# Interleaving the space stage's work on VectorE and moving its normalisations and sums to two other engines

**Profile.** How to read it: one execution, slowest core, us unless ns; L and a number is a source line. 1 busy time by engine, 2 the same in 40 slices (tenths; PEclk the granted TensorE clock), 3 DMA queues, 4 the chain that set the end, 5 groups by cost and what they waited for, 6 DMA issues and landing times.

```text
span 514.1 us, 12669 instructions
## 1 busy us (share of the span) xinstructions
PE 403.1 (78%) x3397; PEld 345.3 (67%) x3397; DVE 374.7 (73%) x1565; ACT 223.2 (43%) x624; POOL 182.1 (35%) x235
## 2 busy tenths in 40 slices
PE   0499899999999974199999917888887259999950
PEld 0277687787777863099999914666675149999940
DVE  3447888798888845558898845888876628889844
ACT  1546466375474513057777601111110037777720
POOL 4699301130330305324554520143333504455440
PEclk9979999999999976579999965555655559999985
DMA  7960000000000001212222150000000212222218
GB/s 161 299 158 2 1 1 5 19 23 3 22 17 8 22 1 42 70 52 63 77 67 72 51 152 27 6 28 28 24 23 21 71 43 69 61 72 72 67 39 239
DMA packets 41050, 29.31 MB, mean 57 GB/s; under 512 B 5936, under 2 KB 37456, under 8 KB 41008
## 3 DMA queue, kind: packets, MB, share of 16 engines
q1 hardware_dynamic: 30336, 16.66, 12.9%
q0 software_dynamic: 4544, 9.38, 5.1%
q10 hardware_dynamic: 6128, 2.76, 2.0%
HBM read 16.23 MB, written 12.55 MB: 56 GB/s over the span
## 4 chain that ended last, share of the span: by engine, by line
PE 55%; DVE 22%; issue 9%; ACT 6%; DMA 5%; POOL 1%; DVEq 0%; ACTq 0%; SPq 0%; POOLq 0%
PE banks L1508 14%; PE banks L1518 13%; PE banks L1693 2%; PE banks L1692 2%; PE banks L898 2%; PE banks L1691 2%; PE banks L1500 2%; DMA x_rows<-in_L_attn_a_x_dram 2%; DMA results<-expert_results 2%; PE banks L1708 2%; PE banks L814 1%; PE banks L1694 1%; ACT q_t L1237 1%; PE banks L1709 1%; DVE at_xn L1022 1%
## 5 line engine op out<-in xcount | busy, mean ns | idle before, releaser
L660 POOL DMA_INDIRECT expert_inputs<-ro_rows,ro_slots x64 | 63.5, 993 | 205.0 <-DVE ro_slots L654 190.4
L1487 POOL DMA_INDIRECT expert_results<-ex_y,ex_to x78 | 75.6, 970 | 98.3 <-DVE ex_y L1564 87.9
L1508 PE MATMUL banks<-ex_x_t,ex_w_of_tile 128*128 128x128 f32 x624 | 86.5, 284 | 1.4 <-ACT ex_x_t L1595 1.4
L1518 PE MATMUL banks<-ex_w_of_tile,ex_h 128*128 128x128 f32 x624 | 83.3, 277 | 1.1 <-DVE ex_y_raw L1561 0.7
L1508 PEld LDWEIGHTS banks<-ex_x_t,ex_w_of_tile 128*128 128x128 f32 x624 | 79.2, 199 | 2.8 <-ACT ex_x_t L1595 2.8
L1518 PEld LDWEIGHTS banks<-ex_w_of_tile,ex_h 128*128 128x128 f32 x624 | 76.7, 194 | 1.5 <-issue 1.4
L1599 ACT COPY ex_w_of_tile<-w 128x512 f32 x78 | 48.2, 619 | 15.6 <-DVE plan L709 15.6
L1545 DVE TENSOR_SCALAR ex_h<-banks,b 128x128 f32<-128x128 f32 x156 | 46.7, 340 | 8.2 <-PE banks L1508 8.0
L1607 ACT ACTIVATE ex_h<-banks,b 128x128 f32<-128x128 f32 x156 | 48.3, 360 | 2.3 <-PE banks L1508 2.3
L1595 ACT COPY ex_x_t<-banks 128x128 f32<-128x128 f32 x78 | 20.7, 265 | 53.6 <-PE banks L1500 53.6
L1500 PE MATMUL banks<-const,ex_x_in 128*128 128x128 f32 x78 | 22.2, 285 | 23.5 <-issue 12.0
(11 more groups left out here) (256 smaller groups left out, 879.7 us busy)
## 6 DMA issues: line engine op xcount, KB each, us to landing
ex_x_in<-expert_inputs SPq DMA_DIRECT2D x78, 65.0 KB
w<-in_L_ffn_W_dram SPq DMA_DIRECT2D x1, 2048.0 KB, 9.0
w<-in_L_ffn_W_dram SPq DMA_DIRECT2D x8, 256.0 KB, 7.2
results<-expert_results SPq DMA_DIRECT2D x6, 256.0 KB, 4.2
expert_results<-ex_y,ex_to POOLq DMA_INDIRECT x78
expert_inputs<-zero_rows SPq DMA_DIRECT2D x2, 520.0 KB, 9.6
expert_inputs<-ro_rows,ro_slots POOLq DMA_INDIRECT x64, 2.4
results<-expert_results SPq DMA_DIRECT2D x2, 512.0 KB, 6.3
```

The source lines that it names most:

```text
L660: self.nc.gpsimd.indirect_dma_start(rows_out[:, :], bass.IndirectOffsetOnAxis(ap=self.slots[n.par][:, 2 * u + k:2 * u + k + 1], axis=0), s ...
L1487: nc.gpsimd.indirect_dma_start(rows_out[:, :], bass.IndirectOffsetOnAxis(ap=to[j][:], axis=0), y[j][:], None).then_inc(stored[j], 16)
L1508: mm = pe.matmul(h_ps[j % 2][f // 2][:, P * (f % 2):P * (f % 2) + P], w1[j % GROUP][:, P * f:P * f + P], x_t[j % 2][:], start=True, stop=True)
L1518: mm = pe.matmul(y_ps[j % 2][:, 0:D], h[j % 2][:, f, :], w2[j][:, D * f:D * f + D], start=(f == 0), stop=(f == FB - 1))
```

**Old kernel.**

- median of 3 runs: 515.18 us (514.96 to 516.79)
- the profiled execution: time, span: 516.13 us, 514.1 us
- busy of the span: TensorE (PE), DVE, ScalarE (ACT), POOL: 78%, 73%, 43%, 35%
- chain that ended last: PE, DVE, issue, ACT: 55%, 22%, 9%, 6%
- space stage, from its first sum to the end of its plan: 303.74 to 411.8 us
- end of each pair (L1794): first, second, last: 317.91, 328.96, 397.02 us

**Computes.**

```python
def _L0_ffn_ref(x, router_w, router_b, W1, b1, W2, b2):
    ...
    logits = jnp.einsum('bsd,de->bse', x, router_w) + router_b
    topk_scores, topk_idx = jax.lax.top_k(logits, TOP_K)          # 2 of 8
    topk_gates = jax.nn.softmax(topk_scores, axis=-1)
    ...  # h = relu(x @ W1[e] + b1[e]); sum over the chosen e of gate * (h @ W2[e] + b2[e])

def _reference_tuple_inner(x, ...):                               # attention b: the space stage
    dt = jnp.exp(log_dt)
    mag = jnp.exp(-jnp.exp(log_Lam_real) * dt)
    Lbar_r = mag * jnp.cos(Lam_imag * dt)
    Lbar_i = mag * jnp.sin(Lam_imag * dt)
    Bu_r = jnp.einsum('blh,nh->bln', x, dt * B_real)
    Bu_i = jnp.einsum('blh,nh->bln', x, dt * B_imag)
    def step(carry, bu):
        sr, si = carry
        bur, bui = bu
        nr = Lbar_r * sr - Lbar_i * si + bur
        ni = Lbar_r * si + Lbar_i * sr + bui
        return ((nr, ni), (nr, ni))
    ...
    y = jnp.einsum('lbn,hn->blh', SR, C_real) - jnp.einsum('lbn,hn->blh', SI, C_imag) + D * x
    out = y @ W_out.T + b_out

x = L0_attn_a_x                                                   # [2, 1024, 128] float32
x = x + _L0_attn_a_ref(_layernorm(x), ...)                        # gated slot attention
x = x + _L0_ffn_ref(_layernorm(x), ...)
x = x + _L0_attn_b_ref(_layernorm(x), ...)
x = x + _L0_ffn_ref(_layernorm(x), ...)                           # same weights as the first
```

**Change tried.** The change acts on the space stage and on the parts of the router that both routing stages share.

- DVE: the steps of the pairs are no longer done one pair after the other. One step of pair n's recurrence, one of the norm of pair n-1, one of the choice of pair n-2 and the statistics of pair n+2 take turns.
- The choice of pair n-2, and with it the ranks and slots of the same pair, are in one body; before, the choice was that of pair n-1 and the slots those of n-2.
- Both normalisations of x are done by ACT as scale times x plus a shift, with the shift computed from the negated mean, which DVE writes in an added small instruction for each norm.
- The sum of the two results and the sum with x are done by POOL, except for the first two pairs. POOL also adds the output bias to x; the product with a row of ones that did this on PE is gone.
- Two router steps are gone, in the first routing too: the conversion of the indices to float, and the copy of the gates to the rows.
- The projection in has two banks and is issued one pair ahead; the projection out is split in a part from the input, issued early, and a part from the states. The router's transposes and logits get banks of their own in this stage.

```diff
+def scalar_shift(nc, act, ln, shifted, count):
+
+
+    for u in range(2):
+        ins = nc.scalar.activation(ln.shift[:, u:u + 1], ln.minus_mean[:, u:u + 1], ACT.Copy, scale=ln.rstd[:, u:u + 1])
+    ins.then_inc(shifted, 1)
+    wait(act, shifted, count)
...
+    def scalar_normed(self, act, n):
+        nc, s, ln = self.nc, self.s, self.ln
+        wait(act, s.rstd, n.k + 1)
+        scalar_shift(nc, act, ln, s.shift, n.n + 1)
+        wait(act, self.scattered(n.par), n.k_half * 64)
+        for u in range(2):
+            nc.scalar.activation(self.rows[n.par][:, u, :, 0:D],
+                                 chunk_rows(self.m, n, u).unsqueeze(1).to_broadcast([P, 2, D]),
+                                 ACT.Identity, bias=ln.shift[:, u:u + 1], scale=ln.rstd[:, u:u + 1])
+        ids = self.m.c["ids"][:, bass.ds(n.n * 4, 4)].rearrange("p (u k) -> p u k", u=2)
+        nc.scalar.copy(self.rows[n.par][:, :, :, D], ids).then_inc(s.xn, 1)
...
         wait(dve, s.index, (n.k + 1) * 2)
-        nc.vector.tensor_copy(self.index_f[:], self.index[:, :, 0:2]).then_inc(s.index_f, 1)
-        wait(dve, s.index_f, n.k + 1)
-        nc.vector.tensor_tensor(self.picks[:].rearrange("p u k e -> p (u k) e"),
-                                m.c["experts"].unsqueeze(1).to_broadcast([P, 4, E]),
-                                self.index_f[:].rearrange("p u k -> p (u k)").unsqueeze(2).to_broadcast([P, 4, E]),
+        nc.vector.tensor_tensor(self.picks[:],
+                                m.c["experts"].unsqueeze(1).unsqueeze(1).to_broadcast([P, 2, 2, E]),
+                                self.index[:, :, 0:2].unsqueeze(3).to_broadcast([P, 2, 2, E]),
                                 ALU.is_equal).then_inc(s.picks, 1)
...
+    def gate(self, n, k):
+        return self.rows[n.par][:, :, k, D + 1]
+
+    def gate_first(self, dve, n):
+        wait(dve, self.s.gate_sum, n.k + 1)
+        self.nc.vector.reciprocal(self.gate(n, 0), self.gate_sum[:]).then_inc(self.s.gate1, 1)
+
+    def gate_second(self, dve, n):
+        wait(dve, self.s.gate1, n.k + 1)
+        self.nc.vector.tensor_tensor(self.gate(n, 1), self.gate(n, 0), self.e_margin[:], ALU.mult).then_inc(self.s.gates, 1)
...
+    def sums_of_results(eng, unit, n):
+
+
+        if n.n < 2:
+            eng.wait_ge(arrived[n.n], 32)
+        elif n.n == 2:
+            for later in arrived[2:]:
...
+        first, second = (m.results[:, choice, bass.ds(n.n * 2, 2), :] for choice in range(2))
+        unit.tensor_tensor(second, first, second, ALU.add).then_inc(s.both, 1)
+        wait(eng, s.both, n.n + 1)
+        x = m.x[:, bass.ds(n.n * 2 * D, 2 * D)]
+        unit.tensor_tensor(x, second.rearrange("p u d -> p (u d)"), x, ALU.add).then_inc(s.sum, 1)
+
+    def with_bias(n):
+        return m.results[:, 0, bass.ds(n.n * 2, 2), :]
...
     def tensor(pe):
-        def out(n):
+        def out_of_input(n):
             wait(pe, s.x3, n.n)
+            for u in range(2):
+                pe.matmul(out_ps[:, D * u:D * u + D], x_t[n.par][:, u, :], m.out_x[:], start=(u == 0), stop=False,
+                          skip_group_check=True)
+
+        def out_of_states(n):
+            wait(pe, s.back_cos, n.n + 1)
+            for u in range(2):
+                pe.matmul(out_ps[:, D * u:D * u + D], back_cos[:, u].rearrange("s b t -> s (b t)"), m.out_cos[:],
+                          start=False, stop=False, skip_group_check=True)
             wait(pe, s.back_sin, n.n + 1)
             for u in range(2):
-                to = out_ps[:, D * u:D * u + D]
-                pe.matmul(to, x_t[n.par][:, u, :], m.out_x[:], start=True, stop=False)
-                pe.matmul(to, m.c["ones"][0:1, :], m.b_out[0:1, :], start=False, stop=False)
-                pe.matmul(to, back_cos[:, u].rearrange("s b t -> s (b t)"), m.out_cos[:], start=False, stop=False)
-                mm = pe.matmul(to, back_sin[:, u].rearrange("s b t -> s (b t)"), m.out_sin[:], start=False, stop=True)
+                mm = pe.matmul(out_ps[:, D * u:D * u + D], back_sin[:, u].rearrange("s b t -> s (b t)"), m.out_sin[:],
+                               start=False, stop=True, skip_group_check=True)
             mm.then_inc(s.out_ps, 1)
...
         def body(n):
-            if not is_first(n):
-                out(n.step(-1))
-            x_transposed(n)
-            if not is_first(n) and not is_first(n.step(-1)):
-                r.tensor_ranks(pe, n.step(-2))
-            into(n)
+            if not is_last(n):
+                x_transposed(n.step(1))
+            out_of_input(n)
+            if not is_last(n):
+                into(n.step(1))
             if not is_first(n):
                 r.tensor_transposed(pe, n.step(-1))
+            if n.n >= 2:
+                r.tensor_ranks(pe, n.step(-2))
+            out_of_states(n)
+            if not is_first(n):
                 r.tensor_logits(pe, n.step(-1))
 
+        x_transposed(FIRST2)
+        into(FIRST2)
         over_pairs(body, NPAIR)
-        out(LAST2)
+        r.tensor_transposed(pe, LAST2)
         r.tensor_ranks(pe, LAST2.step(-1))
-        r.tensor(pe, LAST2)
+        r.tensor_logits(pe, LAST2)
+        r.tensor_ranks(pe, LAST2)
...
         def end(n):
             wait(dve, s.out_ps, n.n + 1)
+            wait(dve, s.with_bias, n.n + 1)
             x = m.x[:, bass.ds(n.n * 2 * D, 2 * D)]
-            nc.vector.tensor_tensor(x, out_ps[:, 0:256], x, ALU.add).then_inc(s.x3, 1)
+            nc.vector.tensor_tensor(x, out_ps[:, 0:256], with_bias(n).rearrange("p u d -> p (u d)"),
+                                    ALU.add).then_inc(s.x3, 1)
 
         def body(n):
-            if not is_last(n):
-                residual(n.step(1))
+            last, chosen = n.step(-1), n.step(-2)
             if not is_first(n):
-                end(n.step(-1))
-                r.vector_norm(dve, n.step(-1), s.x3)
+                end(last)
+            turn_cos(n)
             if not is_first(n):
-                if not is_first(n.step(-1)):
-                    r.vector_place(dve, n.step(-2))
-                r.vector_normed(dve, n.step(-1))
-            recur(n)
-            if not is_last(n):
-                normed(n.step(1))
+                r.norm_stats(dve, last, s.x3)
+            turn_sin(n)
             if not is_first(n):
-                r.vector_choose(dve, n.step(-1))
+                r.norm_moments(dve, last)
+            if n.n >= 2:
+                r.add_bias(dve, chosen)
+            turn(n)
+            if not is_first(n):
+                r.norm_ends(dve, last)
+            if n.n >= 2:
+                r.find_tops(dve, chosen)
+            scan(n, 0)
+            if n.n >= 2:
+                r.find_indices(dve, chosen)
+                r.subtract_tops(dve, chosen)
+            scan(n, 1)
+            if n.n >= 2:
+                r.pick(dve, chosen)
+            turn_back(n, m.cos, back_cos, s.back_cos)
+            if n.n >= 2:
+                r.mark(dve, chosen)
+            turn_back(n, m.sin, back_sin, s.back_sin)
+            if n.n >= 2:
+                r.mark_both(dve, chosen)
+                r.gate_total(dve, chosen)
+            if n.n + 2 < NPAIR:
+                input_stats(n.step(2))
+            if n.n >= 2:
+                r.gate_first(dve, chosen)
+            if n.n + 2 < NPAIR:
+                input_moments(n.step(2))
+            if n.n >= 2:
+                r.gate_second(dve, chosen)
+                r.vector_ranks(dve, chosen)
+            if n.n + 2 < NPAIR:
+                input_ends(n.step(2))
+            if n.n >= 2:
+                r.vector_slots(dve, chosen)
...
+        r.vector_logits(dve, LAST2.step(-1))
+        r.vector_marks(dve, LAST2.step(-1))
+        end(LAST2)
+        r.norm_stats(dve, LAST2, s.x3)
+        r.vector_gates(dve, LAST2.step(-1))
+        r.norm_moments(dve, LAST2)
+        r.norm_ends(dve, LAST2)
...
+        def normed(n):
+            wait(act, s.rstd, n.n + 1)
+            scalar_shift(nc, act, ln, s.shift, n.n + 1)
+            wait(act, s.x_t_ps, n.n)
+            for u in range(2):
+                ins = nc.scalar.activation(xn[:, u, :], chunk_rows(m, n, u), ACT.Identity,
+                                           bias=ln.shift[:, u:u + 1], scale=ln.rstd[:, u:u + 1])
+            ins.then_inc(s.xn, 1)
...
+            if not is_last(n):
+                x_transposed(n.step(1))
             if not is_first(n):
                 r.scalar_norm(act, n.step(-1))
-            if not is_last(n):
-                input_norm(n.step(1))
+                r.scalar_normed(act, n.step(-1))
+            if n.n >= 2:
+                r.scalar_margin(act, n.step(-2))
             if not is_first(n):
                 r.scalar_transposed(act, n.step(-1))
-                r.scalar_margin(act, n.step(-1))
+            if n.n + 2 < NPAIR:
+                input_norm(n.step(2))
+                normed(n.step(2))
...
     def gpsimd(pool):
+        def add_bias(n):
+            wait(pool, s.sum, n.n + 1)
```

(8 more changed lines are left out.)

**Effect.** Run time went down by 1.4%.

| | before | after |
|---|---|---|
| median | 515.41 us (514.96 to 516.79, 4 runs) | 508.95 us (506.43 to 509.60, 4 runs) |
| ratio, 95% interval | | 0.9859 (0.9818 to 0.9901) |
| profiled execution: time, span | 516.13 us, 514.1 us | 506.43 us, 504.6 us |
| PE, DVE, ACT, POOL busy | 78%, 73%, 43%, 35% | 75%, 70%, 49%, 39% |

A forecast was written before the change was run, and what follows sets the result against it. Two rings, 9.8 us through DVE and PE and 9.9 through POOL, were to set 10.0 us a pair against 11.1. Pairs and tail gave 10 us, the first routing 0.5: 504.5 us, range 499.5 to 510.5.

The forecast's parts named there:

- DVE and PE take turns: Space stage before: DVE turns states back, PE projects out in eight products, DVE waits for the last; a pair takes 11.10 us.
- POOL's ring: Space stage: POOL's scatters about 5.0 us, two sums of about 1 us, DVE's statistics to slots about 2.6; 9.9 us a pair.
- The ring through DVE and PE: Space stage: 6.3 us of DVE's body, PE's ranks 0.9, four products from the states 2.3; with hand-overs 9.8 us a pair.
- The work and the clock: Space stage: DVE's work falls from 9.85 to 7.5 us a pair, PE's to 8.1; the clock stays at its lower level.
- the chain of turning back, eight products and the wait of DVE: Space stage before: this chain and DVE's work must both shrink; DVE busy 9.85 and PE 9.71 of 11.10 us a pair.
- First pair: Space stage: 2.3 us earlier, as only half of the products follow its states, less 0.5 for the longer start.
- Second pair: Space stage: takes 4.3 us less, as it has no choice to make.
- Six more pairs: Space stage, after the second pair: six at 10.0 us and about 3 us of last choice, 63 in place of 68.
- the last choice: Space stage: about 3 us of it fall before the last pair's end, counted in the 63 us.
- The tail: End of the space stage: 1 us longer, through ACT's added steps.
- The first routing: First routing: 0.5 us gained from the two small steps gone from each pair, where little hangs on DVE.
- The sum: Whole kernel: 10 us from the pairs and tail together, 0.5 us from the first routing; forecast 504.5 us.

**Why the forecast held in its range and not in its steps.**

**The main cause.** The kernel fell from 515.41 to 508.95 us (ratio 0.9859). The change frees the pairs of the space stage of PE's bias products and of a quarter to a third of DVE's work (9.87 us busy a pair before, 6.4 to 7.5 after), and then takes most of it back with a wait it makes itself. ACT's normalisation of the router's rows writes one of two buffers, and the scatters that read it start only after the previous body's last instruction. ACT waits 3.0 to 3.8 us a pair for them to land, and the gates, the ranks and the output products of the states stand behind that wait in the order of ACT and PE, though they don't need the buffer. From the fourth pair on a pair takes 10.7 to 11.6 us, against 11.1 before. With a third buffer alone the kernel took 496.73 us (0.9639), and with two buffers and only the order of those instructions swapped 496.42 us (0.9651). The wait in that place costs 11 to 12 us, by the ratios and by the medians, nearly twice what the change gained.

**What sets the period.** A ring is a circle of waits from one pair to the next; the longest one sets the time of a pair. The forecast said that DVE and PE take turns and that two rings of nearly the same length, one through DVE and PE and one through POOL's scatters and sums, set 10 us a pair. This step failed. It left out a third ring: slots, scatters, their landing, the rows' buffer, ranks, slots. It was 10.81 us long, and the two that were forecast lay below it. With the sums back on DVE and two buffers, POOL's ring was cut, and yet the period rose from 10.8 to 11.4 us; the kernel took 510.13 us (0.9883). With the third buffer POOL's ring did appear, at 9.00 us in place of the 9.9 forecast. The terms of the forecast, 5.0 us of scatters, two sums of 1 us and 2.6 us of DVE, come to 9.6 and not 9.9; measured, they were 4.8, 1.6 and 2.6 us, as a 128x256 sum took 0.73 us and not the 1 us that the tables' sums had suggested. The ring through DVE and PE was set too long as well, at 9.8 us: with three buffers and the sums on DVE pairs took 7.3 to 8.1 us, 8.07 in one at the lower clock in which DVE did wait for PE, and the kernel 489.85 us (0.9470).

**The work and the clock.** The forecast gave DVE 7.5 us of work a pair. It was 6.28 us with the third buffer, and 6.37 in one pair of the changed kernel; the 7.46 us of the next pair hold 1 us of an instruction drawn out beside POOL. The forecast also kept the clock at its lower level. In the changed kernel the third pair ran at a granted clock of 1.00, from 321.91 to 328.26 us, and from there to 388 us the mean was 0.58; before, it was 0.53 from 321 to 388 us.

**What bound the kernel before.** The forecast named the chain of turning back, eight products and the wait of DVE, and rightly asked for both DVE's work and that chain to shrink. Two runs sharpen it. With the two small router steps taken out of the kernel before, the period stayed at 11.1 us, DVE's wait for PE grew from 0.39 to 0.79 us, and there was no gain to be measured (1.0032, 0.9987 to 1.0076). With only the four bias products taken off PE and the bias added by POOL, the kernel before took 503.87 us (0.9797). One part of the change, put into the kernel before, gives 11 us; all of it gives 6.5. The clock has a small share in the 11: the kernel before took 10.96 us for its one pair at a granted clock of 0.66 and 11.11 at 0.50, and this one 10.48 at 0.66.

**First pair.** Forecast 1.8 us less, measured 0.5 (13.69 against 14.17 us from the first sum). The price of POOL's sums beside DVE was left out of the sum. With these sums moved back from POOL to DVE it was 11.81 us, and 11.82 with the third buffer as well.

**Second pair.** Forecast 4.3 us less, measured 3.9 (7.14 against 11.05 us): close. It has no choice to make.

**Six more pairs.** Forecast 63 us, measured 63.18, by errors that cancel: 60 us for six periods of 10.0 and 3 for the last choice were in truth one of 6.35, four of 10.7 to 11.6 and one of 12.9. The third pair is short because no scatter is out yet: POOL did nothing from 321.91 to 328.26 us. A sum that comes out is no proof of its terms. That the measured time lies in the range is luck, owed to the short third pair: had it taken the forecast 10.0 us, the kernel would have come to some 512.6 us by this estimate (508.95 + 3.65), above the range's 510.5.

**The tail.** Forecast 1 us longer, measured 2.3 (17.10 against 14.79 us from the last end to the plan). ACT's added steps are there, and 0.91 us of the same wait for a scatter; with the third buffer the tail was 16.22 us.

**The first routing.** Forecast 0.5 us, and the profiled execution shows 1.84 us (210.60 against 212.44 us). The two router steps alone gave 0.75 us there in their one trace. But one trace each can't carry this: the kernel before with only the bias moved to POOL, whose first routing is unchanged, had its first plan at 211.28 us, and four more kernels with the changed routing had it at 210.64, 211.26, 211.49 and 215.50 us. A gain in the first routing is not shown.

**The sum.** Forecast 504.5 us, measured 508.95. The stage gave 7.0 us in the profiled execution, where 10 were forecast. The largest misses in it are the first pair and the tail, 1.3 us each, with 0.4 of the second pair. That execution was the fastest of the four, at 506.43 us. The other three took 2.4 to 3.2 us more at a lower mean clock, 0.839 against 0.852; they have no trace, so where they lost it stays open.

**What to carry to other kernels.**

When steps are moved later in a software pipeline, go through every buffer they release and count in bodies how long its next writer has to wait: here a move of one step to the end of a body made two buffers one too few. In each engine's stream, put what may have to wait for a transfer behind what need not; it was worth as much here as the third buffer. And before a stage is rewoven, take the one removable piece out of the engine that ends the wait and time it alone.

**What the runs showed of the hardware.**

POOL's elementwise sums stretch some of DVE's instructions and not others. After the change (timeline), in the first body and, in the last two lines, in a later one:

```profile
308.24 0.73 POOL L1781 TENSOR_TENSOR x_rows<-results,x_rows 128x256 f32<-128x256 f32 x1
...
308.60 0.41 DVE L1874 TENSOR_TENSOR at_table_product<-banks,sin_table 128x256 f32<-128x256 f32 x1
...
309.04 0.73 POOL L2027 TENSOR_TENSOR results<-x_rows,b_out_rows 128x256 f32<-128x256 f32 x1
309.12 0.93 DVE L1881 TENSOR_TENSOR at_table_product<-sp_in_cos,at_table_product 128x256 f32<-128x256 f32 x1
309.73 0.91 POOL L1778 TENSOR_TENSOR results<-results 128x256 f32<-128x256 f32 x1
310.08 1.63 DVE L1888 TENSOR_TENSOR_SCAN at_table_product<-mag,at_table_product 128x128 f32<-128x128 f32 x2
...
314.04 0.72 POOL L2027 TENSOR_TENSOR results<-x_rows,b_out_rows 128x256 f32<-128x256 f32 x1
314.11 0.68 DVE L1863 TENSOR_SCALAR sp_ln_minus_mean<-sp_ln_mv 128x2 f32<-128x2 f32 x1
...
344.21 1.21 DVE L688 TENSOR_TENSOR ro_before<-ro_marked 128x8 f32<-128x8 f32 x1
344.65 0.73 POOL L1778 TENSOR_TENSOR results<-results 128x256 f32<-128x256 f32 x1
```

The instructions of the first body before the change, with POOL idle:

```profile
310.40 0.41 DVE L1773 TENSOR_TENSOR at_table_product<-banks,sin_table 128x256 f32<-128x256 f32 x1
310.85 0.42 DVE L1777 TENSOR_TENSOR at_table_product<-sp_in_cos,at_table_product 128x256 f32<-128x256 f32 x1
311.31 0.74 DVE L1782 TENSOR_TENSOR_SCAN at_table_product<-mag,at_table_product 128x128 f32<-128x128 f32 x2
```

The sum of two tiles in SBUF went from 0.42 to 0.93 us and the two scans from 0.74 to 1.63 us. The product that reads one operand from PSUM ran beside POOL's sum L1781 and kept its 0.41 us. POOL's own sums were stretched too, from 0.72 to 0.91 us. Two instructions with little data were drawn out most: the negated mean (L1863) took 0.68 us where it otherwise takes 0.16 to 0.17, and the mark ahead of the ranks (L688) took 1.21 us in two of the later bodies and 0.15 to 0.17 in all others. With the sums on DVE L688 never took more than 0.17 us. In the changed kernel DVE waited for ACT behind the mark, until 347.46 us, so this cost the period nothing, and the loss is the first pair's. It need not stay so: in the kernel with the order swapped three such marks took 0.73, 0.72 and 0.68 us ahead of the ranks; what that costs there was not measured. The Trainium skill, page "SBUF — State Buffer", section "Who interferes with whom", says that a DVE instruction with two SBUF inputs contends with a GpSimd instruction that reads SBUF, for a shared port pair that one of them holds alone. The trace agrees, with 0.93 against 0.42 us for such an instruction and 0.41 against 0.41 us for the one with a single SBUF input. L1863 was drawn out with a single one, so two inputs are not the only case.

A wait on one instruction holds back all that follows in its engine's stream: the exponential (L624) needs nothing of the scatter, and its input was written by 342.90 us (L664). It started at 347.23 us, 0.08 us after the start of the copy that closes the rows. The Trainium skill, page "Trainium Architecture — The Big Picture", section "Inside one NeuronCore", says that each engine has an instruction stream of its own and that the streams synchronise only through semaphores. The trace agrees: DVE had 11.2 us of idle time in four pairs for four exponentials of 0.20 us each.
